# Linear attention and a gated feed-forward on eight cores: tile 1 and weight block 0 in one load, a new opening, no block construct, later loads spread over the jobs

**Trace summary.** How to read it: one execution, slowest core, us unless ns; L and a number is a source line. 1 busy time by engine, 2 the same in 40 slices (tenths; PEclk the granted TensorE clock), 3 DMA queues, 4 the chain that set the end, 5 groups by cost and what they waited for, 6 DMA issues and landing times.

```text
span 318.7 us, 3985 instructions; the slowest of 8 cores (317.8 to 318.7 us)
## 1 busy us (share of the span) xinstructions
PE 313.9 (99%) x1427; PEld 261.4 (82%) x1427; DVE 199.7 (63%) x295; ACT 171.1 (54%) x279; POOL 197.6 (62%) x180
## 2 busy tenths in 40 slices
PE   8999999999999999999999999999999999999996
PEld 6898888888888888888888888888888888888885
DVE  4749987999455947795215785687423574775022
ACT  2699988665524697428114479544602459832100
POOL 3759999999943497356921189654870338747310
PEclk9999999999999999999999999999999999999999
DMA  6999131500115060400024042050025000000002
GB/s 182 310 293 344 61 97 39 176 24 0 66 70 130 2 194 4 119 15 0 35 99 132 2 127 71 0 134 1 1 88 169 8 1 2 0 0 0 2 33 99
DMA packets 11475, 24.92 MB, mean 78 GB/s; under 512 B 1216, under 2 KB 1472, under 8 KB 10944
## 3 DMA queue, kind: packets, MB, share of 16 engines
q1 hardware_dynamic: 11456, 24.67, 24.9%
HBM read 20.46 MB, written 4.21 MB: 77 GB/s over the span
## 4 chain that ended last, share of the span: by engine, by line
PE 98%; DVE 0%; ACT 0%; issue 0%
PE psum L964 30%; PE psum L963 30%; PE psum L965 30%; PE psum L985 4%; PE psum L970 2%; PE psum L979 1%; PE psum L1052 0%; PE psum L1051 0%; PE psum L1050 0%; ACT pair_hi L444 0%; DVE ka_hi L809 0%; DVE res L932 0%
## 5 line engine op out<-in xcount | busy, mean ns | idle before, releaser
L963 PE MATMUL psum<-pair_hi,w_hi 128*128 128x512 f32 x304 | 118.3, 389 | 0.0
L964 PE MATMUL psum<-pair_lo,w_hi 128*128 128x512 f32 x304 | 118.3, 389 | 0.0
L965 PE MATMUL psum<-pair_hi,w_lo 128*128 128x512 f32 x304 | 118.3, 389 | 0.0
L963 PEld LDWEIGHTS psum<-pair_hi,w_hi 128*128 128x128 f32 x304 | 57.1, 188 | 12.1 <-POOL pair_lo L276 0.2
L965 PEld LDWEIGHTS psum<-pair_hi,w_lo 128*128 128x128 f32 x304 | 57.1, 188 | 11.9
L964 PEld LDWEIGHTS psum<-pair_lo,w_hi 128*128 128x128 f32 x304 | 57.1, 188 | 11.7
L523 ACT ACTIVATE ex<-psum,vecs 128x512 f32<-128x512 f32 x32 | 24.8, 774 | 55.1 <-PE psum L965 55.1
L276 POOL TENSOR_TENSOR pair_lo<-pair_raw,pair_hi 128x512 fp32r<-128x512 f32 x32 | 41.3, 1313 | 7.7 <-ACT pair_hi L444 7.7
L775 DVE TENSOR_TENSOR_SCAN y_raw<-ones,carry,psum 128x512 f32<-128x512 f32 x32 | 39.2, 1268 | 0.6
L755 DVE SCALAR_TENSOR_TENSOR pair_raw<-xn,vecs,psum 128x512 f32<-128x512 f32 x32 | 23.6, 744 | 20.0 <-ACT psum L469 9.3
L324 POOL TENSOR_TENSOR y_raw<-y_raw,qq 128x512 f32<-128x512 f32 x16 | 21.0, 1314 | 20.4 <-DVE qq L782 19.4
(11 more groups left out here) (78 smaller groups left out, 491.1 us busy)
## 6 DMA issues: line engine op xcount, KB each, us to landing
res<-x_tok SPq DMA_DIRECT2D x16, 256.0 KB, 4.6
res<-x_t SPq DMA_DIRECT2D x4, 1024.0 KB, 5.7
out_t<-res SPq DMA_DIRECT2D x15, 256.0 KB, 2.1
w_raw<-weights SPq DMA_DIRECT2D x3, 1024.0 KB, 12.8
w_raw<-weights SPq DMA_DIRECT2D x2, 1536.0 KB, 21.1
xn<-x_t SPq DMA_DIRECT2D x6, 512.0 KB, 6.2
rows<-stat_rows SPq DMA_DIRECT2D x3, 512.0 KB, 5.0
w_raw<-weights SPq DMA_DIRECT2D x4, 256.0 KB, 5.9
```

The source lines that it names most:

```text
L963: pe.matmul(to, w_hi[:, n, c], hi[:, c], start=(c == 0), stop=False)
L964: pe.matmul(to, w_hi[:, n, c], lo[:, c], start=False, stop=False)
L965: return pe.matmul(to, w_lo[:, n, c], hi[:, c], start=False, stop=(c == CB - 1))
```

**Starting point.**

| what | value |
|---|---|
| time, median of 3 runs | 320.88 us |
| span of the profiled execution, slowest core | 318.7 us |
| spans of the 8 cores | 317.8 to 318.7 us |
| granted TensorE clock, all cores | 0.999 to 1.000 |
| TensorE busy | 313.9 us, 99% of the span |
| VectorE, ScalarE, GpSimd busy | 63%, 54%, 62% |
| DMA moved | 24.92 MB, mean 78 GB/s |
| TensorE's share of the chain that ended last | 98% |

**Reference program.**

```python
xn = layernorm(x)                              # x: 8 x 2048 x 512, over the last axis, eps 1e-5
def attn(x):                                   # 16 heads of 32
    q, k, v = split(x @ Wqkv.T + bqkv, 3)
    q, k = elu(q * scale) + 1, elu(k * scale) + 1
    kv_cumsum, k_cumsum = cumsum(k * v, time), cumsum(k, time)
    denom = clip(sum(q * k_cumsum, head), 1e-3)
    return (q * kv_cumsum / denom) @ Wproj.T + bproj
def ffn(x):
    prev = x shifted by one token, zero first
    xr, xk = mu_r * x + (1 - mu_r) * prev, mu_k * x + (1 - mu_k) * prev
    return sigmoid(xr @ W_r.T) * (relu(xk @ W_k.T) ** 2 @ W_v.T)
out = x + attn(xn) + ffn(xn)
```

**Modification.** Tile 1's tokens and weight block 0 lie side by side in a new input of each core and come in one load of 512 KB, into a buffer that `res` and `rows` now share. Tile 1 is normalised, transposed and rounded in two halves, the first rounded by VectorE, the second by ScalarE. The epsilon of the layer norm becomes a third group of `stats`, so that `bn_aggr` gives the variance with it and a separate step goes. The ramp reads one column, broadcast, and the two ramp products between the first transposes go. The engines' programs are written without the block construct. SyncE's weight loads from block 10 on, the loads of the next group's tokens and the loads of `x` wait for jobs of TensorE, in smaller pieces than before.

```diff
-W_BATCHES = [(0, 1), (1, 2), (2, 3), (3, 4), (4, 8), (8, 12), (12, 16), (16, 22), (22, 28)]
+W_BATCHES = [(0, 1), (1, 2), (2, 3), (3, 4), (4, 8), (8, 10)] + [(n, n + 1) for n in range(10, 28)]
...
-        res = sb("res", [P, TILES, G])
-        rows = sb("rows", [P, 2, G])
+        front = sb("front", [P, TILES + 2, G])
+        res, rows = front[:, 0:TILES], front[:, TILES:TILES + 2]
+
+        tile1_w0 = front[:, TILES - 1:TILES + 1]
+        w0_raw = tile1_w0[:, 1].rearrange("p (c o) -> p c o", o=P)
...
-        stats = sb("stats", [P, TILES, 6])
+        stats = sb("stats", [P, TILES, 9])
...
+        def home(g, t):
+            return res[:, (0, 3, 2, 1)[t] if g == 0 else t]
...
+            start = (FIRST + t) * G + (HALF if t == 1 else 0)
+            return psum[:].rearrange("p b g -> p (b g)")[:, start:start + G].rearrange("p (c k) -> p c k", k=P)
+
+
+        PIECES = [(0, 0, CB), (1, 0, CB // 2), (1, CB // 2, CB), (2, 0, CB), (3, 0, CB)]
+        FIRST_PIECES = 3
...
-        block = ctx.enter_context(nc.Block())
-
-        @block.sync
-        def _(sp):
+        def sync_program(sp):
             def load_tile(g, t):
-                sp.dma_start(res[:, t], tok_rows[g][:, t]).then_inc(tok_loaded[t], 16)
-
-            def load_tokens(g):
-                if g > 1:
-                    sp.wait_ge(out_stored, 16 * CB * (g - 1))
-                elif g == 1:
-                    sp.wait_ge(tile_T, TILES)
-                for t in range(TILES):
-                    load_tile(g, t)
+                sp.dma_start(home(g, t), tok_rows[g][:, t]).then_inc(tok_loaded[t], 16)
+
+            def behind_job(g, n):
+
+                m, e = JOBS[n]
+                sp.wait_ge(mm[m], CB * g + e + 1)
+
+            def load_x(g, e):
+                sp.dma_start(res[:, e], x_t[g][:, e]).then_inc(x_loaded[e], 16)
 
             def load_xt(g, half):
                 sp.dma_start(xn[:, 2 * half:2 * half + 2, PAD:PAD + G], x_t[g][:, 2 * half:2 * half + 2]).then_inc(xt_loaded[half], 16)
@@ -227,25 +235,45 @@
                 sp.dma_start(w_raw[:, first:end], weights[first:end].rearrange("n p c o -> p n c o")).then_inc(w_loaded[b], 16)
 
             load_tile(0, 0)
-            load_tile(0, 1)
-            load_weights(0)
+            sp.dma_start(tile1_w0, first).then_inc(tok_loaded[1], 16)
             load_weights(1)
             load_tile(0, 2)
+            load_tile(0, 3)
             load_weights(2)
-            load_tile(0, 3)
+            load_weights(3)
             sp.dma_start(vecs[:], vectors).then_inc(vec_loaded, 16)
-            load_weights(3)
-            for b in range(4, len(W_BATCHES)):
-                load_weights(b)
+            load_weights(4)
+            load_weights(5)
+            for n in range(3, 6):
+                behind_job(0, n)
+                load_weights(w_batch(n + 7))
+
+            sp.wait_ge(tile_T, len(PIECES))
+            for n in range(6, 9):
+                behind_job(0, n)
+                load_weights(w_batch(n + 7))
+                load_tile(1, n - 6)
+            behind_job(0, 9)
+            load_weights(w_batch(16))
+            load_weights(w_batch(17))
+            behind_job(0, 10)
+            load_tile(1, 3)
+            behind_job(0, 11)
+            load_weights(w_batch(18))
+            for n in range(12, 16):
+                behind_job(0, n)
+                load_weights(w_batch(2 * n - 5))
+                load_weights(w_batch(2 * n - 4))
+            behind_job(0, 16)
+            load_weights(w_batch(27))
 
             for g in range(GROUPS):
-                if g < LAST:
-                    load_tokens(g + 1)
-
-                    sp.wait_ge(stats_done, TILES * (g + 2))
-                else:
+                if 0 < g < LAST:
                     sp.wait_ge(out_stored, 16 * CB * g)
-                sp.dma_start(res[:], x_t[g]).then_inc(x_loaded, 16)
+                    for t in range(TILES):
+                        if t > 0:
+                            behind_job(g, t - 1)
+                        load_tile(g + 1, t)
                 if g < LAST:
 
                     sp.wait_ge(stat_T, g + 1)
...
+                        behind_job(g, 9)
+                    sp.dma_start(rows.rearrange("p s g -> p (s g)"),
                                  stat_rows[g + 1:g + 2].rearrange("a r k -> a (r k)").broadcast_to([P, 2 * G])).then_inc(rows_loaded, 16)
                     sp.wait_ge(edge_done, g + 2)
                     load_xt(g + 1, 0)
                     load_xt(g + 1, 1)
+
+                    sp.wait_ge(stats_done, TILES * (g + 2))
+                    for e in range(CB):
+                        behind_job(g, (21 if g == 0 else 14) + e)
+                        load_x(g, e)
...
+            def w0_low_by_halves():
+                pool.wait_ge(w_hi_ready, 1)
+                for c, done in ((0, w0_lo_first), (CB // 2, w_lo_pool)):
+                    half = slice(c, c + CB // 2)
+                    minus_hi(w_lo[:, 0, half], w0_raw[:, half], w_hi[:, 0, half]).then_inc(done, 1)
...
-                pool.wait_ge(x_loaded, 16 * (g + 1))
+                pool.wait_ge(x_loaded[e], 16 * (g + 1))
...
+            pool.memset(stats[:, :, 6:8], 0.0)
+            pool.memset(stats[:, :, 8:9], C * LN_EPS)
...
             tile_inverse(1)
-            pool.wait_ge(tile_norm, 2)
-            w_low(0)
+            pool.wait_ge(tile_norm, FIRST_PIECES)
+            w0_low_by_halves()
             w_low(1)
             tile_inverse(2)
             tile_inverse(3)
-            pool.wait_ge(tile_norm, TILES)
+            pool.wait_ge(tile_norm, len(PIECES))
...
-                act.wait_ge(tile_T, t + 1)
-                round_hi(tile_of(s_pair(0)[0], t), x_T(t)).then_inc(xs_hi_done, 1)
+                act.wait_ge(tile_T, t + 1 if t == 0 else t + 2)
+                c = CB // 2 if t == 1 else 0
+                round_hi(tile_of(s_pair(0)[0], t)[:, c:], x_T(t)[:, c:]).then_inc(xs_hi_done, 1)
...
             w_high(1)
-            w_high(2)
             tile_copy(0)
             tile_copy(1)
+            w_high(2)
             w_high(3)
...
-                dve.bn_stats(stats[:, t], res[:, t]).then_inc(stats_done, 1)
+                dve.bn_stats(stats[:, t, 0:6], home(g, t)).then_inc(stats_done, 1)
 
             def aggregate(g, t):
                 dve.wait_ge(stats_done, TILES * g + t + 1)
+
                 to = mean_rstd[:, 0:2 * TILES].rearrange("p (s t) -> p t s", t=TILES)[:, t]
                 return dve.bn_aggr(to, stats[:, t])
 
-            def tile_epsilon(t):
-                dve.wait_ge(tile_mean, t + 1)
-                dve.tensor_scalar(rstd_col[:, t:t + 1], rstd_col[:, t:t + 1], LN_EPS, None, ALU.add).then_inc(tile_var, 1)
-
-            def tile_normalise(t):
+            def normalise_piece(n):
+                t, first, end = PIECES[n]
+                x = home(0, t)[:, first * P:end * P]
                 dve.wait_ge(tile_rstd, t + 1)
-                dve.tensor_scalar(res[:, t], res[:, t], mean_rstd[:, t:t + 1], mean_rstd[:, TILES + t:TILES + t + 1],
+                dve.tensor_scalar(x, x, mean_rstd[:, t:t + 1], mean_rstd[:, TILES + t:TILES + t + 1],
                                   ALU.subtract, ALU.mult).then_inc(tile_norm, 1)
+
+            def tile1_high_first():
+                dve.wait_ge(tile_T, 2)
+                dve.tensor_copy(tile_of(s_pair(0)[0], 1)[:, 0:CB // 2], x_T(1)[:, 0:CB // 2]).then_inc(tile1_hi_first, 1)
 
             def tile_low(t):
                 hi, lo = s_pair(0)
+                if t == 1:
+                    dve.wait_ge(tile1_hi_first, 1)
                 dve.wait_ge(xs_hi_done, t + 1)
...
-            dve.memset(ka_hi[:, 0].bitcast(F32), 1.0).then_inc(ramp_ready, 1)
+            dve.memset(ka_hi[:, 0, 0:1].bitcast(F32), 1.0).then_inc(ramp_ready, 1)
             dve.wait_ge(consts_ready, 1)
             def tile_moments(t):
                 tile_stats(0, t)
-                aggregate(0, t).then_inc(tile_mean, 1)
-                tile_epsilon(t)
+                aggregate(0, t).then_inc(tile_var, 1)
 
             tile_moments(0)
             tile_moments(1)
-            tile_normalise(0)
-            tile_normalise(1)
+            for n in range(FIRST_PIECES):
+                normalise_piece(n)
+            tile1_high_first()
             tile_low(0)
             tile_low(1)
             tile_moments(2)
             tile_moments(3)
-            tile_normalise(2)
+            normalise_piece(3)
             dve.wait_ge(vec_loaded, 16)
             dve.tensor_scalar(rest[:], vecs[:, VEC_MU_R * CB:(VEC_MU_K + 1) * CB], -1.0, 1.0, ALU.mult, ALU.add)
             dve.tensor_scalar(vecs[:, 0:2 * CB], vecs[:, 0:2 * CB], scale_b, None, ALU.mult).then_inc(vec_ready, 1)
-            tile_normalise(3)
+            normalise_piece(4)
...
+            one = ka_hi[:, 0, 0:1]
+
             def ramp(count):
                 for _ in range(count):
```

(100 more changed lines are left out.)

**Outcome.** The edit cost 0.56% of the run time.

The changed kernel takes 322.51 us (median of 6 runs, 321.94 to 323.02 us), the kernel before 320.66 us (median of 6 runs, 320.28 to 342.02 us). The ratio is 1.0056 with a 95% interval of 1.0045 to 1.0067: slower by about 1.8 us, which is clear of the noise and well under 2%. The profiled execution took 321.94 us, with a span of 320.6 us on its slowest core (core 7); before, the slowest core was core 6 with 318.7 us.

A forecast was written before the change was run, and what follows sets the result against it. The prediction took TensorE to bound the kernel, its products unchanged. 320.9 us less 0.6 for the opening and 0.3 for the block construct, with 0.1 given back, made 320.1 us; range 319.0 to 321.2 us.

The forecast's parts named there:

- I put the merged load at 5.5 us: Opening: tile 1 with weight block 0 lands at 5.5 us, first product at 8.5 us, 0.6 us gained.
- The strongest way to the slower side: Merged load lands at 6.8 us, first product slips to 9.8 us, a later stall of 0.3 us: 321.8 us.
- The shorter steps: Opening: ramp products gone, epsilon step dropped, tile 1 rounded in halves, ramp sooner: some 1.0 us less; landing to product 3.0 us.
- The block construct: At the kernel's two ends: without the construct perhaps 0.3 us goes.
- The spread loads: First group, GpSimd with next to no slack: a late block or tile could give back 0.1 to 0.3 us.

**Why the prediction was wrong.**

The forecast was 320.1 us, a gain of 0.8 us over 320.9 us, with a range of 319.0 to 321.2 us; the kernel took 322.5 us, about 1.8 us more than the kernel before.

**The main cause: tile 1 now waits for weight block 0.** On the slowest core VectorE began tile 1's statistics at 4.62 us before and at 7.13 us after, 2.51 us later. With the two loads apart again and everything else of the change kept, the kernel took 319.92 us against 320.75 us of the kernel before (ratio 0.9977, 0.9966 to 0.9988). The merged load, with the fall of the clock that comes of it, thus turns a gain of 0.7 to 0.8 us into a loss of 1.8 us. Its bytes are those of the two loads that it replaces, and it lands when block 0 alone landed: it released ScalarE at 5.78 to 7.43 us over the eight cores, and block 0 alone had done so at 5.90 to 7.31 us. But tile 1 had been there before it, and tile 0's normalisation, queued on VectorE behind tile 1's statistics, now waits too. The Trainium skill, page "DMA: Bandwidth & Descriptors", section "Bandwidth", advises loads of at least 1 MiB for most of the peak bandwidth; that rule is about bandwidth, and here 512 KB in one load came out slower than the same bytes in two of 256 KB (322.5 against 319.9 us), since VectorE needed only the first half.

**The step that failed: "I put the merged load at 5.5 us".** It landed at 7.13 us on the slowest core and at 5.78 to 7.43 us over the eight, so the first product came at 10.63 us and not at 8.5 us. The prediction had the deciding fact beside it, that block 0 had released ScalarE only at 6.82 us; it put the merged load between that and tile 1's 4.62 us and gave no reason for 5.5 us. An even flow of bytes is no reason here: in the kernel before DMA moved 41 GB/s from 4.4 to 4.8 us, nothing from 4.8 to 5.2 us and 10 GB/s from 5.2 to 5.6 us, after 230 GB/s in the 0.4 us ahead of that. On this core tile 1 had landed before this hole and block 0 behind it. The strongest way to the slower side that the forecast named was a landing at 6.8 us, a first product at 9.8 us and a later stall of 0.3 us, 321.8 us in the end. The late landing is what happened, and it was held too unlikely: 321.8 us lay outside the forecast's own range. The later stall did not come on the slowest core (302.53 us from tile 2's transposes to the last product against 302.44 us); the fall of the clock did. That 321.8 us also leaves out the 0.3 us that the forecast counted for the block; with it the same sum gives 321.5 to 321.6 us.

**A step that was missing: the clock.** The late landing leaves TensorE idle from about 6.35 us to 8.62 us. Its granted clock then stood at 0.64 in the mean from 9 to 11 us, and at 0.50, that is 1.2 GHz, from 11 to 13 us; from 13 us on it was 1.00 again. It fell on six of the eight cores of the profiled execution, and 40 of the 48 core spans over six executions have a mean clock of 0.989 to 0.995, as the cores with a fall have; in the compared executions of the kernel before every core is at 0.999 or 1.000. The price is 1.07 us in a pair of cores that differ in little else: they got their merged load at 7.13 and 7.14 us, the one with the fall began tile 2's transposes at 15.54 us, the other, with 16 ramp products ahead instead of 12, at 14.47 us. Over the six fallen cores it is 0.6 to 1.4 us. The Trainium skill, page "TensorE: Matmul & The Clock Gate", section "Part 1: The HAM clock gate (the "warmup" mystery)", describes the lower clock as the idle state which activity releases. The traces agree with it in that the 0.50 stood only in or behind an idle stretch (1.3 to 3.1 us in the changed kernel) and went after TensorE had been busy again. With 16 ramp products the lower mean clock is in 11 of 56 core spans, but the kernel still took 322.38 us, because one fallen core of eight is enough. Its one execution without a lower clock on any core took 321.28 us, still about 0.5 us above the kernel before, so the late landing costs time by itself too.

**The shorter steps: the right sign and nearly the right size.** The forecast had some 1.0 us less for the opening's own steps and 3.0 us from landing to first product; it is 3.31 us where the clock stays. Against the old steps without any wait it is 0.65 us less (3.31 us against 3.96 us, measured in the old kernel with the merged load alone). On the slowest core before it was 4.53 us, because there the ramp, up to 6.95 us, held the transposes back; the earlier ramp takes that away too. From tile 1's statistics to tile 2's transposes it was 8.51 us on that core and is 7.32 us without a fall, 1.2 us less.

**The block construct: the right sign, sized too small.** Forecast 0.3 us. On the slowest cores the end of the span behind the last product's start went from 3.13 to 2.53 us (over the cores, from 2.99 to 2.53 us by the medians), and the timed runs lie 1.3 us above their own slowest span instead of 1.8 us: together 1.0 to 1.1 us. In the kernel before with nothing but the block construct left out it was about 0.6 us; that is read from ends alone, as its time at full clock was not measured, and where the rest comes from is open. (The 2.2 us given for the kernel before at the outset compare the span of one execution with the median of others.)

**The spread loads: about nothing on the slowest core of the changed kernel.** Forecast 0.1 to 0.3 us given back. ScalarE waited 0.54 us for block 15, and from tile 2's transposes to the last product it took 302.53 us on the slowest core against 302.44 us before. But once the opening is early, something of the size shows: with the two loads apart, that stretch took 302.41 to 303.19 us over the cores (before, 302.40 to 302.84 us), so up to some 0.7 us of the opening's gain may be lost again on a core. On the core with 303.19 us, ScalarE waited 4.75 us for the statistics rows (2.83 us before), GpSimd 1.27 us for ScalarE and TensorE 0.46 us at 76 us. That the weight transfers running until then delay those rows, and that this delay reaches TensorE, is argued from the trace and was not tried.

**The sum**, for the slowest cores: landing +2.51 us, clock about +1.1 us, shorter steps and earlier ramp about -1.2 us, middle +0.09 us, end -0.60 us, which is the +1.9 us of the spans (318.7 to 320.6 us); 0.5 us less outside the span, and the other executions, whose slowest spans reach 321.7 us, bring it to 1.8 us between the medians.

**What to carry to other kernels.**

Merge two loads only if whoever waits for the first can also wait for the second: here the merged load landed when the later one had, and each engine whose order puts other work behind that wait was delayed with it. To place the landing, take the time at which the later of the two landed in the trace and not a mean rate, since the rate in the first microseconds had holes here. When a wait moves in front of TensorE, ask how long it will then be idle and what clock the rows show after such a stretch; and where eight cores start together, count how often any of them falls, since the slowest sets the time.

**What the runs showed that was not expected.**

On the slowest core the first load burst has a hole: in the kernel before next to nothing moves from 4.4 to 5.6 us, and in the changed kernel, with other loads in the queue, 67 GB/s from 4.4 to 4.8 us and 31 GB/s from 4.8 to 5.2 us. The columns are those of the stretches above, GB/s last. The kernel before on core 6, then the changed one on core 7:

```profile
4.00:4.40 0.40, 0.40 (x2) 0.30 (x2) 0.37 (x2) 0.00 (x0) 0.00 (x0) 1.00 1.15 230
4.40:4.80 0.40, 0.40 (x2) 0.30 (x2) 0.37 (x3) 0.00 (x0) 0.00 (x0) 1.00 1.16 41
4.80:5.20 0.40, 0.40 (x3) 0.30 (x2) 0.40 (x1) 0.00 (x0) 0.34 (x1) 1.00 0.00 0
5.20:5.60 0.40, 0.40 (x3) 0.30 (x2) 0.33 (x3) 0.00 (x0) 0.23 (x1) 1.00 0.03 10
```

```profile
4.40:4.80 0.40, 0.40 (x2) 0.31 (x2) 0.33 (x2) 0.00 (x0) 0.00 (x0) 1.00 0.79 67
4.80:5.20 0.40, 0.40 (x2) 0.31 (x2) 0.00 (x0) 0.00 (x0) 0.28 (x1) 1.00 0.07 31
```

The place and the depth differ by core: between 4.0 and 5.6 us seven of the eight cores of the kernel before have a stretch of 0.4 us with 36 GB/s or less, core 7 has none under 72 GB/s, and core 5 of the changed kernel, where the merged load landed first, none under 108 GB/s. What makes the holes is open. The merged load, issued at the same time on every core, released VectorE between 5.79 and 7.44 us on the eight cores of one execution, 1.65 us apart, nearly as much as the whole measured change. And after an idle stretch the clock did not always fall: on core 6 of the changed kernel TensorE had idled 1.3 us ahead of its transposes at 7.75 us and kept the full clock; on core 2, with as long an idle stretch and the transposes at 7.56 us, the rows show 0.65 in the stretch from 9 to 10 us and 0.50 behind it; and with 16 ramp products one core idled 2.64 us and kept the full clock. So the length of the idle stretch alone does not tell here whether the clock falls.
